# Dealing the products of probabilities and values evenly to TensorE's four column groups

### What does this kernel compute?

```python
def _L0_attn_ref(x, W_qkv, b_qkv, W_out, b_out, w_sur, b_sur, threshold):
    importance = jax.nn.sigmoid(jnp.einsum('btc,c->bt', x, w_sur) + b_sur)
    spikes = (importance > threshold).astype(x.dtype)
    ...
    tq, sq = _expmap0_split(q)
    tk, sk = _expmap0_split(k)
    neg_inner = jnp.einsum('bhie,bhje->bhij', tq, tk) - jnp.einsum('bhid,bhjd->bhij', sq, sk)
    dist = jnp.arccosh(jnp.maximum(neg_inner, 1.0 + 1e-07))
    scores = -dist ** 2 / np.sqrt(D)
    scores = jnp.where(causal[None, None], scores, -jnp.inf)
    attn = jax.nn.softmax(scores, axis=-1) * spike_mask
    y = jnp.einsum('bhij,bhjd->bhid', attn, v)
    ...
x = x + attention(layernorm(x)); x = x + ffn(layernorm(x))
```

### Which lines change?

Each entry of `VALUES` now names its column group. The eight products of the upper half of the queries (c = 1) keep theirs, j % 4. The four of the lower half (c = 0) go to group 3 - j in place of j. Their widths are 512, 384, 256 and 128 columns for j = 0 to 3, and those of c = 1 are 512 for j = 0 to 4, then 384, 256 and 128. So the groups hold 1,536, 1,280, 1,024 and 768 columns before and 1,152 each after. The number, shapes and order of the products are unchanged, as is the sum over the groups.

```diff
-VALUES = [(1, j) for j in range(8)] + [(0, j) for j in range(4)]
+VALUES = ([(1, j, j % 4) for j in range(8)] + [(0, j, 3 - j) for j in range(4)])
...
-                for i, (c, jt) in enumerate(VALUES):
+                for i, (c, jt, part) in enumerate(VALUES):
                     k, o = PLACE[c, jt]
-                    w, q = width(c, jt), 32 * (jt % 4)
+                    w, q = width(c, jt), 32 * part
                     v = Vg[:, jt, u, (1 - c) * VW:2 * VW]
                     last = mm(PS[q:q + (1 + c) * VW, O0, BANK - w:BANK], v, PT[:, u % 2, k, o:o + w],
                               start=(i < 4), stop=True, skip_group_check=True)
```

### Where does the old version spend its time?

One profiled execution on the slowest core, in us unless ns is written; L12 is line 12 of the kernel. 1 busy time (PEld: TensorE's weight loads), 2 busy tenths in 40 slices (PEclk: granted clock), 3 DMA queues, 4 the chain that ended last, 5 costly groups with the idle time before them and its releaser, 6 DMA issues.

```text
span 786.3 us, 10640 instructions
## 1 busy us (share of the span) xinstructions
PE 624.4 (79%) x3513; PEld 360.5 (46%) x3513; DVE 641.4 (82%) x1161; ACT 626.7 (80%) x482; POOL 120.5 (15%) x75
## 2 busy tenths in 40 slices
PE   2636565978897979888889797979788979868997
PEld 1322223544553536354545363636354535455674
DVE  5887998798979697989896969798989796975152
ACT  2223988799979799999997979999999797983631
POOL 2025005000100030103000301020103010304000
PEclk9856556789869799798986979979898697987999
DMA  4004330000000000000000000000000000000000
GB/s 111 0 0 51 84 107 28 14 14 14 14 15 14 14 15 13 14 13 13 13 13 13 13 10 17 9 18 12 15 13 13 0 1 0 1 1 1 1 25 30
DMA packets 13561, 15.08 MB, mean 19 GB/s; under 512 B 2400, under 2 KB 7904, under 8 KB 13536
## 3 DMA queue, kind: packets, MB, share of 16 engines
q1 hardware_dynamic: 12528, 14.23, 7.0%
q10 hardware_dynamic: 1008, 0.53, 0.3%
HBM read 9.50 MB, written 4.19 MB: 17 GB/s over the span
## 4 chain that ended last, share of the span: by engine, by line
PE 41%; ACT 26%; issue 16%; DVE 15%; DMA 1%; SPq 1%; ACTq 0%; DVEq 0%
PE PS L862 14%; ACT X L410 11%; PE PS L845 7%; ACT Z L411 7%; PE PS L870 6%; DVE Z L620 4%; PE PS L886 4%; DVE Z L633 3%; ACT PT L420 3%; PE PS L848 2%; ACT Z L406 2%; ACT L410 2%; ACT L449 1%; PE PS L928 1%; PE PS L939 1%
## 5 line engine op out<-in xcount | busy, mean ns | idle before, releaser
L620 DVE TENSOR_SCALAR_CACHE_REDUCE Z<-PS 128x512 f32<-128x512 f32 (+3 forms) x384 | 195.1, 554 | 67.1 <-PE PS L848 61.8
L862 PE MATMUL PS<-ident,Z 128*128 128x128 f32 x1152 | 202.7, 305 | 43.1 <-ACT PT L420 43.1
L420 ACT ACTIVATE PT<-PS 128x512 f32<-128x512 f32 x288 | 163.6, 602 | 67.8 <-PE PS L870 61.7
L862 PEld LDWEIGHTS PS<-ident,Z 128*128 128x128 f32 x1152 | 157.0, 159 | 81.3 <-ACT PT L420 42.8
L629 DVE TENSOR_TENSOR Z<-Z,X 128x4616 f32<-128x4616 f32 x32 | 178.6, 5588 | 0.0
L845 PE MATMUL PS<-Ks,Qs 64*128 64x512 bf16 (+3 forms) x384 | 147.8, 415 | 25.9 <-DVE Z L620 21.4
L633 DVE TENSOR_TENSOR Z<-Z 128x4616 f32<-128x4616 f32 x32 | 158.6, 4960 | 0.0
L311 POOL TENSOR_TENSOR Dg<-nident,Z 128x1024 bf16<-128x1024 f32 x32 | 70.0, 2188 | 534.4 <-DVE Z L633 534.4
L886 PE MATMUL PS<-PT,Vg 128*18 128x512 f32 (+7 forms) x768 | 110.3, 615 | 42.1 <-DVE yS L640 42.1
L410 ACT ACTIVATE X<-Z,mhalf 128x4616 f32<-128x4616 f32 x32 | 132.3, 4136 | 12.8 <-DVE Z L624 12.6
L411 ACT ACTIVATE Z<-Z,phalf 128x4616 f32<-128x4616 f32 x32 | 132.1, 4128 | 0.0
(11 more groups left out here) (131 smaller groups left out, 358.3 us busy)
## 6 DMA issues: line engine op xcount, KB each, us to landing
Qs<-qk_parts SPq DMA_DIRECT2D x56, 48.0 KB
Ks<-qk_parts SPq DMA_DIRECT2D x56, 48.0 KB
qk_parts<-Z SPq DMA_DIRECT2D x6, 256.0 KB, 3.9
qk_parts<-PT SPq DMA_DIRECT2D x6, 256.0 KB, 3.2
xres<-in_L_attn_x SPq DMA_DIRECT2D x4, 256.0 KB, 5.6
out<-X SPq DMA_DIRECT2D x4, 256.0 KB, 2.3
Qs<-qk_parts SPq DMA_DIRECT2D x28, 32.0 KB
Ks<-qk_parts SPq DMA_DIRECT2D x28, 32.0 KB
```

Source lines behind the costliest of these rows:

```text
L420: nc.scalar.activation(PT[:, u % 2, k, :], PS[:, T0 + k % NTB, :], ACT.Exp, scale=-SIGMA).then_inc(p_ready, 1)
L620: nc.vector.tensor_scalar(Z[:, u, own:own + w], PS[:, Z0 + i % NZB, 0:w], ONE_EPS, None, ALU.max, ALU.min, accum_out=Z[:, u, col:col + 1]) ...
L862: mm(PS[:, bank, o:o + P], Z[:, u, OFF[t] + jt * P:OFF[t] + (jt + 1) * P], ident[:], is_transpose=True, start=(o == 0), stop=True, skip_gr ...
```

### What were the times without the change?

| | |
|---|---|
| median of 3 runs | 785.48 us (784.08 to 788.32) |
| the profiled execution, its span | 786.3 us |
| TensorE busy (weight loads apart) | 624.4 us, 79% |
| VectorE busy | 641.4 us, 82% |
| ScalarE busy | 626.7 us, 80% |
| GpSimd busy | 120.5 us, 15% |
| the changed products, L886 | 110.3 us busy, 768 instructions; 4% of the chain that ended last |
| the chain by engine | PE 41%, ACT 26%, issue 16%, DVE 15% |

### Faster or slower?

Change in run time: +3.7%.

The kernel with the even deal takes 815.4 us (810.75 to 826.67, 3 runs) against 785.48 us. The ratio is 1.037, with a 95% interval of 1.028 to 1.046. The profiled execution took 810.75 us; its span is 808.9 us, 22.6 us more than the 786.3 us of the profiled execution before. The execution of 826.67 us counts as slow, over 1.5% above the fastest, so it is in the median but not in the ratio.

What follows compares the result with a forecast made beforehand. It took steady steps to be held by the wait for VectorE's copy of yS and by ScalarE's square root and table load, so they gain zero; only the tail gives 0.7 us: 785.5 - 0.7 = 784.8 us, between 777 and 792.

Steps and rivals of the forecast that it cites:

- That the products get shorter: The twelve products of each unit, probabilities times values: 2.73 us at full clock becomes 2.05, 0.68 us saved per unit.
- The saving of 22 us of TensorE's time: All 32 units: 0.68 us saved in each, 22 us of TensorE's busy time in all, more at half clock.
- That none of it lies on the path: Steady steps: the shorter blocks save no time there; only the last unit, in the tail, may give back about 0.7 us.
- the 0.7 us that I gave the last unit: Last unit, in the tail: the only place where the shorter block may save time, about 0.7 us.
- the lengthened wait for the copy of yS: Between a step's two blocks: the shorter first block lengthens TensorE's wait for VectorE's copy, 2.79 us in the step read.
- So the sum over the steady steps is zero: Steady steps: second block ends 0.68 us earlier, but ScalarE's exponentials start only at 407.98 after its table load; gain zero.
- The rival: After the second block: more TensorE idling lowers the clock, nine bins cost 5.7 us a step, three steps 17 us; 802 us.
- the slower side: Whole kernel: the outcome that the change makes it slower, given a chance of 0.22.

### Why was the prediction wrong?

**The main cause.** The kernel became 3.7% slower because more of its steps get TensorE's half clock in their last third, where scores and bins by turns feed VectorE and ScalarE. An average step has 9.2 us of it there after the change and 5.5 us before, and takes 41.5 in place of 39.9 us; thirteen steps make 20.7 of the 22.6 us between the two profiled spans. The half clock in the middle of the steps rose too, from 1.6 to 6.0 us, but steps with 10.2 us of it there and none at the end took 38.7 us, at most 1.4 us above the shortest. The cause was shown by acting on that place alone: five unread products in TensorE's wait of 1.2 us ahead of the last third removed that half clock entirely, and the kernel took 759.1 us with the even deal and 760.0 us with the uneven one. With the end of the steps at full clock the two deals are equal within the intervals (0.7% either way), so no other cost or gain of the even deal shows. That the length of the blocks brings it in, and not the new column groups, was shown too: with a zero product that makes each block as long as before on the new groups, the kernel took 785.2 us.

**That the products get shorter.** I had estimated 2.05 us for the block at full clock, from 2.73 us by the columns of the fullest group. Where the kernel after has the full clock, in its tail, the block measures 2.13 us (timeline of TensorE):

```profile
737.73 2.13 PE L886 MATMUL PS<-PT,Vg 128*18 128x512 f32 x24
```

So the length does go with the fullest group. The Trainium skill, "TensorEngine Tiling (Array Packing)", Tiling Modes, says that different tiles can run their products in parallel; the trace agrees: five products of 128 columns on the whole array took 1.33 us at full clock, so 4,608 columns in turn would take some 9.6 us by an estimate from that row, not 2.13. But in none of the thirteen steps did the second block have the full clock all through: it took 3.37 to 4.05 us, more than the 2.73 us of ten of the thirteen steps before. The saving of 22 us of TensorE's time that I had counted became 2.5 us (110.3 to 107.8).

**That none of it lies on the path.** Right as far as the two kernels with the last third kept at full clock can tell, 759.1 and 760.0 us; the 0.7 us that I gave the last unit, in the tail, is too small to be seen between them. Also right was the lengthened wait for the copy of yS, 51.6 us against 42.1 (timeline of the kernel after, one step):

```profile
406.48 3.34 PE L886 MATMUL PS<-PT,Vg 128*18 128x512 f32 x24
413.16 3.41 PE L886 MATMUL PS<-PT,Vg 128*18 128x512 f32 x24 [3.35 <-DVE yS L640]
```

**The step that failed: "So the sum over the steady steps is zero".** It followed the first bins of one step at an unchanged clock and took that for every step. Yet the steps of the kernel before were not alike: 37.3 to 43.8 us, by the clock that their last third was granted. That was in its trace, in two neighbouring steps, one of 37.3 us and then one of 42.7 us, which is the step that I had read (kernel before: the length of the stretch, the busy us of PE, PEld, DVE, ACT and POOL, then the granted clock as the third number from the right):

```profile
376.00:389.00 13.00, 11.64 (x75) 7.29 (x74) 11.02 (x30) 12.38 (x14) 0.00 (x0) 1.00 0.05 15
416.00:429.00 13.00, 13.00 (x46) 7.17 (x47) 7.91 (x20) 7.55 (x8) 0.00 (x0) 0.50 0.04 8
```

A time of 785 us was a mixture of 7 short and 6 long steps, and an edit that moves TensorE's idle time can change the mixture: after the change it was 3 short and 10 long. The term that I put at zero measured 1.6 us a step.

**The rival had the right kind and the wrong place.** I gave a falling clock as the way to 802 us, with half clock behind the second block, on the first unit's bins, at 5.7 us a step. Such steps came: from 371 to 381 us the clock was 0.52 over the second block and the first bins. The step took 38.7 us all the same, at most 1.4 us over the shortest ones before. ScalarE was in its table load until 379.92 in this step, and its first exponentials came at 380.02, 18.9 us after the step's start, as in a step with the full clock there. The half clock costs in the last third, where a bin's exponentials waited up to 3.50 us. And at 0.22 the slower side had too little weight, with a range that ended at 792 us: the waits of 2.8 us between the blocks and the clock's change within one step were both in the trace before.

**My first explanation fell too.** I had thought that a less busy TensorE simply gets less clock, and that each lost microsecond of it costs. Restoring the length of every block with a zero product did bring back 785.2 us. But with the length restored in the first unit of each step alone it was 800.1 us, in the second alone 816.4 us, with more than the old length 810.5 us at nearly the old mean clock, and with four products less 814.7 us. The time has no order by TensorE's work. The mean step has one by the half clock at its end, from 5.5 us of it in a step of 39.9 us (the kernel of 785.2 us) to 10.8 us in a step of 42.2 us (the kernel of 814.7 us).

**What stays open.** How the length of the blocks decides at which steps the clock falls at the end was not shown. The wait of 1.18 us ahead of the last third does not decide it alone: in the kernel after, both the short step that ends at 399.77 and the long one behind it have this wait, and the four products that follow it take 0.66 us in the first and 1.12 us in the second. Steps of different lengths follow each other in a repeating order in most traces (38.7, 42.8 and 41.4 us after the change), so a step's length seems to bear on what the next one is granted, but no run isolated that.

### What carries over to other kernels?

When three engines are each about 80% busy and the granted clock changes within a step, list the steps one by one with their length and the clock in each part before summing anything: an average hides which part of the step pays for a slow TensorE. Work taken off TensorE can be worth less than nothing, and work that nobody reads can be worth 3% (785 to 759 us), if it fills a wait just ahead of the stretch that feeds the other engines; it must not outlast the wait, since the kernel with 12 products in place of 5 took 796 us. The mean clock of a kernel does not tell its time: 0.83 stood beside 785 and beside 759 us.

### What did the runs show of the hardware?

- The half clock can come behind a short wait, and stay through busy work. In the long step after the change the timeline of TensorE has this wait ahead of the last third:

```profile
426.65 1.12 PE L862 MATMUL PS<-ident,Z 128*128 128x128 f32 x4 [1.18 <-ACT PT L420]
```

  It lasts 1.18 us; from 426 to 440 us TensorE was busy 12.99 of 14 us, at a granted clock of 0.51. The short step before it has the same wait, and the full clock behind it. The Trainium skill, "TensorE: Matmul & The Clock Gate", in its section on the oscillation of the clock gate, tells of a loop whose wait for data, about 3 to 5 us, brings the slow clock back in every turn. Here the clock falls at the end of some steps only, and the wait just ahead is 1.18 us.
- At full clock a block of twelve products on four column groups takes 2.73 us with 1,536 columns on the fullest group and 2.13 us with 1,152, a ratio of 0.78 for 0.75 of the columns.
- Five products of 128 columns in the wait of 1.2 us ahead of the last third left no half clock at the end in any of the thirteen steps, with either deal; without them 10 of 13 steps had it with the even deal and 6 of 13 with the uneven one.
